# Second half of the query products and the row maxima of tiles 0 to 2 alternate by k step instead of by chunk

## The chip, the cores and the metric

The kernel runs on one core of one Trainium2 chip. The metric is the device time of that core in microseconds (us). Before the change three runs gave 780.28, 779.24 and 778.08 us, so the median is 779.24 us. TensorE multiplies, VectorE, ScalarE and GpSimd (POOL) do the elementwise work, SyncE issues all DMAs here.

## The reference, cut to what matters

Four residual blocks follow each other over 1024 tokens of 512 values. Each normalizes its input, computes, normalizes the result and adds it to the stream: a linear-memory attention, a SwiGLU feed-forward block, a causal attention with one key and value head, and a mixture of low-rank experts. The change lies in the third:

```python
qkv = hidden_states @ Wqkv
q = qkv[..., :nH * d].reshape(B, S, nH, d)
k = qkv[..., nH * d:nH * d + d]
v = qkv[..., nH * d + d:]
scores = jnp.einsum('bqhd,bkd->bhqk', q, k) * scale
...
scores = jnp.where(causal[None, None], scores + alibi[None], NEG_INF)
probs = jax.nn.softmax(scores, axis=-1)
attn = jnp.einsum('bhqk,bkd->bqhd', probs, v).reshape(B, S, H)
return attn @ Wo
```

There are 32 heads of 16 values. The reference text writes B, S = 2, 256, but the shape is taken from the input, which is 1 x 1024 x 512: eight tiles of 128 tokens.

## The kernel before, in words

Each engine has its own instruction list, written out in program order, and the lists are tied together by semaphores. An engine works its list strictly in order, so an instruction that waits holds up everything behind it on that engine. Products of 32-bit values are made of three matmuls of split halves (high times high, high times low, low times high).

The attention stage prepares queries and keys in two halves of 512 tokens. A query product is one chunk of 128 query columns for one half, called `queries(n, ks)`: n from 0 to 3 is the first half, 4 to 7 the second. It runs over four k steps of three matmuls of 128x512 each (L1497 to L1499) and goes to one of two PSUM banks in turn. ScalarE takes the high part out of the bank (`q_high`), VectorE the low part (`q_low`, L773), and SyncE moves both by DMA to their rows in `qt` (`queries_in`, L551 to L560). The bank is free for product n + 2 once `q_low(n)` is done.

The softmax needs the maximum of each row first. Tile t's scores are computed for that alone, in pieces: TensorE writes one piece to one of three PSUM banks (`s1_item`, L1488, with a mask matmul at L1491), VectorE reduces it (`row_maxima`). Tile 0 has 8 pieces of four heads (four matmuls of 128 columns and a mask of 512), tile 1 has 16 of two heads (two of 256 and a mask of 256), tile 2 has 32 of one head (one matmul of 384; VectorE adds the mask in the same instruction, L796). Tiles 0 and 1 are reduced by L800. After its last piece VectorE computes the tile's shift (L810 to L813). One more item then turns the shift on TensorE (L1482), VectorE copies it out (L819), and SyncE puts it into four rows of `qt` (`shift_rows_in`, L569). The 38 items ahead of the attention slots, 24 pieces of tiles 0 and 1, 12 of tile 2 and the turns of tiles 0 and 1, are the early items. Their order is a list of lists, written by hand in `early_maxima_order`, and TensorE and VectorE take them in this same order.

Then come the slots: for each query tile t, scores again in a transposed layout (`s2_piece`, L1574, mask L1577), exponentials on ScalarE (L1149), and the products with the values (L1586). The remaining row maxima are spread over the slots, two after each score matmul in the first ones. The first slot waits until all eight low parts are made (L1662), and the first slot of a tile waits until that tile's shift rows have landed (L1667).

SyncE's list has, in this order: the shift rows of tile 0, of tile 1, the twelve transfers of the second half's queries (256 KB each by the page), the shift rows of tile 2, and the expert weights. GpSimd splits the output weights (L1281 to L1283) as soon as the eighth query product is done.

Of the kernel before, what the change touches and what calls it, by code (L numbers as in the profile page):

```python
# [31 lines left out]
KC = HID // P  # L32
# [26 lines left out]
CHUNKS = HID // P  # L59
# [4 lines left out]
LEAD, DELAY = 3, 3  # L64
EARLY_THIRD = 12
# [51 lines left out]
def score_pieces(t):  # L117

    kw = (t + 1) * P
    out = []
    if kw <= BANK:
        n = BANK // kw
        for j in range(0, PAIRS, n):
            out += [(p, j, n, 0, kw, 0) for p in range(2)]
    else:
        rest = kw - BANK
        n = BANK // rest  # L130
        for j in range(0, PAIRS, n):
            out += [(p, j + i, 1, 0, BANK, 0) for i in range(n) for p in range(2)]
            out += [(p, j, n, BANK, rest, 1) for p in range(2)]
    return out


def early_maxima_order():

    first = [(0, n) for n in range(len(score_pieces(0)) + 1)]
    second = [(1, n) for n in range(len(score_pieces(1)))]
    third = [(2, n) for n in range(len(score_pieces(2)))]
    return [first[0:4] + second[0:2], first[4:6] + second[2:6],
            first[6:8] + second[6:10] + first[8:] + third[0:EARLY_THIRD // 2],
            second[10:] + third[EARLY_THIRD // 2:EARLY_THIRD - DELAY] + [(1, len(second))]
            + third[EARLY_THIRD - DELAY:EARLY_THIRD]]


def row_maxima_order():

    order = sum(early_maxima_order(), [])
    order += [(2, n) for n in range(EARLY_THIRD, len(score_pieces(2)))]
    for t in range(3, NT):
        items = [(t, n) for n in range(len(score_pieces(t)))]  # L160
        order += items[:DELAY] + [(t - 1, len(score_pieces(t - 1)))] + items[DELAY:]
    order.append((NT - 1, len(score_pieces(NT - 1))))
    return order


def attention_slots():
# [19 lines left out]

    start = [t * (t + 1) for t in range(NT)]
    left = row_maxima_order()[len(sum(early_maxima_order(), [])):]
    due = [left.index((t, len(score_pieces(t)))) + 1 if t >= 2 else 0 for t in range(NT)]
    done, credit = 0, 0.0  # L190
# [54 lines left out]
def build(nc, A, out):  # L245

    ctx = ExitStack()
    with ctx:
# [173 lines left out]


        early = early_maxima_order()

        last_use = 4 * batch_base[NT - 1]
# [22 lines left out]
        def span(h):  # L449
            return slice(h * SPAN, (h + 1) * SPAN)  # L450
# [4 lines left out]
        def q_high_of(n):  # L455

            return qh[:, n] if n < CHUNKS else mt_hi[:, n % CHUNKS, span(0)]

        def q_low_of(n):
            return ql[:, n] if n < CHUNKS else mt_lo[:, n % CHUNKS, span(0)]  # L460
# [14 lines left out]
        def f32(ap):  # L475
            return ap.bitcast(F32)
# [127 lines left out]
        def _(dve):  # L604
# [106 lines left out]
            for i in range(NT + 2):  # L711
# [8 lines left out]
                first, last = (HEADS_AT[i], HEADS_AT[i + 1]) if i < 3 else (0, 0)  # L720
# [50 lines left out]
            def q_low(n):  # L771
                dve.wait_ge(q_hi_ready, n + 1)
                dve.scalar_tensor_tensor(q_low_of(n), QP[n % 2], SCALE, f32(q_high_of(n)), ALU.mult, ALU.subtract)\  # L773
                   .then_inc(q_low_ready, 1)

            def k_low(h):

                dve.wait_ge(k_hi_ready, h + 1)
                r = slice(HIGH2, HIGH2 + PD)
                for p in range(2):  # L780
                    ins = dve.scalar_tensor_tensor(kt[r, p, span(h)], KVP[h][r, :], kpick[r, p:p + 1],
                                                   f32(kt[r, p, span(h)]), ALU.mult, ALU.subtract)
                ins.then_inc(k_ready, 1)
# [39 lines left out]
            def early_maxima(place):  # L823
                for item in early[place]:
                    row_maxima(*item)
# [16 lines left out]
            q_low(2)  # L842
            pre_lo(2, 7)
            q_low(3)
            for f in range(CHUNKS):
                if f == 1:
                    k_low(1)
                q_low(CHUNKS + f)
                early_maxima(f)


            def back(t, step):
# [472 lines left out]
        def _(pe):  # L1325
# [170 lines left out]
            def project(h, k, dst, w):  # L1496
                pe.matmul(dst, wkv_hi[:, k, w], mt_hi[:, k, span(h)], start=(k == 0), stop=False)  # L1497
                pe.matmul(dst, wkv_hi[:, k, w], mt_lo[:, k, span(h)], start=False, stop=False)
                return pe.matmul(dst, wkv_lo[:, k, w], mt_hi[:, k, span(h)], start=False, stop=(k == KC - 1))  # L1499

            def queries(n, ks):

                if ks[0] == 0 and n >= 2:
                    pe.wait_ge(q_low_ready, n - 1)
                f = n % CHUNKS
                for k in ks:
                    ins = project(n // CHUNKS, k, QP[n % 2], slice(f * P, (f + 1) * P))
                if ks[-1] == KC - 1:
                    ins.then_inc(q_done, 1)
# [14 lines left out]
            def early_items(place):  # L1524
                for t, n in early[place]:
                    if n < len(pieces[t]):
                        q, j, nh, k0, kw, part = pieces[t][n]
                        pe.wait_ge(q_in[(j + nh - 1) // 4], 48)
                    s1_item(t, n)

            first_half, second_half, whole = range(KC // 2), range(KC // 2, KC), range(KC)
# [25 lines left out]
            pe.wait_ge(k_ready, 1)  # L1557
            early_items(0)
            for f in range(1, CHUNKS):
                queries(CHUNKS + f, whole)  # L1560
                early_items(f)


            def s2_piece(use, t, kb, p, g):
# [165 lines left out]
```

## Time and profile before

| | |
|---|---|
| median of 3 runs | 779.24 us (778.08 to 780.28) |
| profiled execution | 778.07 us, of which span 776.2 us |
| TensorE busy | 743.3 us, 96% of the span |
| VectorE busy | 454.8 us, 59% |
| ScalarE busy | 360.7 us, 46% |
| GpSimd busy | 264.2 us, 34% |
| mean granted TensorE clock | 0.989 of full speed |

The span runs from the first to the last instruction of the one profiled execution; 1.87 us of its time lie around it. TensorE's matmuls are pipelined and their ends are modelled, so two starts in a row say more on its pace than a duration. "Idle before" in a row is the time its engine had nothing to do, with the instruction that released it. The granted clock is the share of full speed (2.4 GHz) that TensorE was allowed; 0.5 is 1.2 GHz.

### The profile page before, as it was taken

Reading aid. Unit: us, or ns where it says so; the run is one execution under the profiler, and the core shown is the slowest. Engines: PE = TensorE matmul, PEld = TensorE weight load, DVE = VectorE, ACT = ScalarE, POOL = GpSimd, SP = SyncE. Lnnn points to the kernel's source line nnn. Section 1 sums busy time; section 2 is a strip of 40 time slices with the busy share of each in tenths; the row PEclk is TensorE's granted clock in tenths of the full one; section 3 lists DMA queues with packets and bytes.
Section 4 is the critical chain, followed back from the end, with each engine's and each line's share of the span. In section 5 each row is a group of like instructions: output and inputs, shape, how many; then the busy total and the mean of one; then the engine's idle time right before and its main releaser. Section 6 shows DMA issues by size and latency. Waiting matters only on the chain.

```text
span 776.2 us, 9718 instructions
## 1 busy us (share of the span) xinstructions
PE 743.3 (96%) x3570; PEld 515.6 (66%) x3570; DVE 454.8 (59%) x1017; ACT 360.7 (46%) x606; POOL 264.2 (34%) x215
## 2 busy tenths in 40 slices
PE   6999997999999999999998899999999999999996
PEld 4568886888888788788776445655545454343884
DVE  5778775421112326411766988787887887234685
ACT  3545555433333533332420455555565666787122
POOL 2755556663367664342502101012000203021233
PEclk9999999999999999999998999999999999999999
DMA  8911001342223223210790680001000000000011
GB/s 330 368 55 69 1 1 41 114 178 96 108 82 100 100 85 102 102 42 0 122 147 12 86 122 3 1 2 53 3 1 1 2 1 1 15 0 1 1 55 54
DMA packets 15988, 51.55 MB, mean 66 GB/s; under 512 B 2435, under 2 KB 3331, under 8 KB 14534
## 3 DMA queue, kind: packets, MB, share of 16 engines
q1 hardware_dynamic: 15942, 50.95, 23.3%
q8 instruction: 28, 0.46, 0.3%
q14 instruction: 18, 0.15, 0.1%
HBM read 41.11 MB, written 2.10 MB: 56 GB/s over the span
## 4 chain that ended last, share of the span: by engine, by line
PE 71%; DVE 8%; DMA 2%; ACT 1%; POOL 1%; issue 1%; SPq 0%; POOLq 0%; DVEq 0%
PE psum L1574 8%; PE psum L1488 8%; PE psum L1586 7%; PE psum L1328 7%; PE psum L1359 7%; PE psum L1361 7%; PE psum L1360 7%; PE psum L1330 6%; PE psum L1329 6%; PE psum L1333 3%; DVE rowmax L800 3%; DVE psum L796 2%; PE psum L1577 2%; DMA qt<-shift_t 2%; PE psum L1497 1%; PE psum L1499 1%
## 5 line engine op out<-in xcount | busy, mean ns | idle before, releaser
L1149 ACT ACTIVATE probs<-psum 128x512 f32<-128x512 f32 x288 | 161.0, 603 | 92.8 <-PE psum L1574 60.1
L1168 POOL TENSOR_TENSOR rstd<-ve,mhalf 128x1 f32<-128x1 f32 x64 | 36.9, 577 | 331.0 <-DVE ve L622 322.3
L1488 PE MATMUL psum<-kt,qt 112*128 112x512 f32 (+3 forms) x384 | 131.0, 398 | 4.6 <-DVE rowmax L800 3.3
L800 DVE TENSOR_REDUCE rowmax<-psum 128x1 f32<-128x512 f32 (+2 forms) x176 | 113.2, 685 | 20.2 <-PE psum L1488 11.0
L1203 POOL TENSOR_TENSOR wf_lo<-wf_raw,wf_hi 128x1536 fp32r<-128x1536 f32 x28 | 98.1, 3503 | 74.4 <-ACT wf_hi L942 74.3
L1574 PE MATMUL psum<-qt,kt 112*128 112x512 f32 x288 | 120.5, 440 | 1.8 <-DMA qt<-shift_t 1.3
L1574 PEld LDWEIGHTS psum<-qt,kt 112*128 112x128 f32 x288 | 53.5, 190 | 61.9 <-ACT probs L1149 49.9
L694 DVE TENSOR_TENSOR hid<-silu,psum 128x512 f32<-128x512 f32 x28 | 19.2, 687 | 127.4 <-PE psum L1361 116.4
L1488 PEld LDWEIGHTS psum<-kt,qt 112*128 112x128 f32 x384 | 70.3, 194 | 30.7 <-DVE rowmax L796 9.9
L796 DVE CUSTOM_DVE_ANT_0 psum<-psum,late 128x512 f32<-128x512 f32 (+1 forms) x128 | 77.6, 647 | 19.5 <-PE psum L1488 18.5
L1359 PE MATMUL psum<-mt_hi,wf_hi 128*128 128x512 f32 x224 | 87.7, 391 | 0.3 <-PE psum L1330 0.3
L1361 PE MATMUL psum<-mt_hi,wf_lo 128*128 128x512 f32 x224 | 87.2, 389 | 0.0
L1360 PE MATMUL psum<-mt_lo,wf_hi 128*128 128x512 f32 x224 | 87.1, 389 | 0.0
L1586 PE MATMUL psum<-probs,vals 128*32 128x512 f32 x576 | 76.7, 605 | 0.7 <-ACT probs L1149 0.7
L942 ACT ACTIVATE wf_hi<-wf_raw 128x1536 fp32r<-128x1536 f32 x28 | 41.6, 1487 | 34.8 <-PE psum L1330 33.4
L942 ACT ACTIVATE hid_hi<-hid 128x512 fp32r<-128x512 f32 x28 | 17.7, 632 | 77.5 <-DVE hid L694 77.5
L1359 PEld LDWEIGHTS psum<-mt_hi,wf_hi 128*128 128x128 f32 x224 | 42.0, 188 | 9.5 <-issue 0.7
L1361 PEld LDWEIGHTS psum<-mt_hi,wf_lo 128*128 128x128 f32 x224 | 42.0, 188 | 8.9
L1360 PEld LDWEIGHTS psum<-mt_lo,wf_hi 128*128 128x128 f32 x224 | 42.1, 188 | 8.6
L1328 PE MATMUL psum<-wf_hi,hid_hi 128*128 128x512 f32 x112 | 44.1, 394 | 0.3 <-DVE hid_lo L698 0.3
L1192 POOL TENSOR_TENSOR x<-x,delta 128x512 f32<-128x512 f32 x27 | 35.2, 1304 | 25.6 <-ACT delta L960 25.6
L1330 PE MATMUL psum<-wf_hi,hid_lo 128*128 128x512 f32 x112 | 43.6, 390 | 0.0
(158 smaller groups left out, 1305.1 us busy)
## 6 DMA issues: line engine op xcount, KB each, us to landing
wf_raw<-in_wf SPq DMA_DIRECT2D x28, 768.0 KB, 4.3
wo_raw<-in_wo SPq DMA_DIRECT2D x9, 1024.0 KB, 11.3
x<-in_x SPq DMA_DIRECT2D x8, 256.0 KB, 9.6
wq_raw<-in_wq SPq DMA_DIRECT2D x8, 256.0 KB, 4.7
qt<-qh SPq DMA_DIRECT2D x8, 256.0 KB, 10.6
qt<-mt_hi SPq DMA_DIRECT2D x8, 256.0 KB, 11.9
out<-x SPq DMA_DIRECT2D x8, 256.0 KB, 2.0
we_raw<-in_we SPq DMA_DIRECT2D x4, 382.0 KB, 7.7
```

The costliest lines, as they stand in the source:

```text
L796: dve.tensor_tensor_reduce(s1_bank(use)[:, 0:kw], s1_bank(use)[:, 0:kw], late[:, BANK - kw:BANK], 1.0, -3e38, ALU.add, ALU.max, rowmax[:, ...
L800: dve.tensor_reduce(rowmax[:, b, part, q, j:j + nh], s1_bank(use)[:, 0:nh * kw].rearrange("p (h k) -> p h k", h=nh), X, ALU.max)\
L1149: act.activation(probs[:, use % P_BUFS, :], s2_bank(use), ACT.Exp).then_inc(p_ready, 1)
L1203: pool.tensor_tensor(wf_lo[:, b, :], wf_raw[:, r, :], f32(wf_hi[:, b, :]), ALU.subtract)\
L1328: pe.matmul(dst, hi, w_hi, start=first, stop=False, skip_group_check=True)
L1330: return pe.matmul(dst, lo, w_hi, start=False, stop=last, skip_group_check=True)
L1359: pe.matmul(dst, wf_hi[:, b, w], mt_hi[:, k, tok], start=(k == 0), stop=False)
L1360: pe.matmul(dst, wf_hi[:, b, w], mt_lo[:, k, tok], start=False, stop=False)
L1361: ins = pe.matmul(dst, wf_lo[:, b, w], mt_hi[:, k, tok], start=False, stop=(k == KC - 1))
L1488: ins = pe.matmul(dst[:, i * kw:(i + 1) * kw], qt[0:STK, j + i, cols(t)], kt[:, q, k0:k0 + kw], start=(i == 0), stop=not diagonal, skip_gr ...
L1574: ins = pe.matmul(dst, kt[:, p, cols(kb)], qt[0:STK, 4 * g:4 * g + 4, cols(t)], start=True, stop=not diagonal, skip_group_check=True)
L1586: ins = pe.matmul(PV[VW * g:VW * (g + 1), :], vals[:, kb, :], probs[:, (4 * batch + g) % P_BUFS, :], start=(kb == 0), stop=(kb == t), skip ...
```

## The change

The early items were in four groups: one behind each of the whole query products 4 to 7. Now there are thirteen: one behind product 4, and one behind each k step of products 5, 6 and 7. Groups hold two to four items. On VectorE the low part of product 5 now stands behind the first group of product 6, that of product 6 behind the first group of product 7, and that of product 7 behind all early items. The keys' low part (`k_low(1)`) stands behind the first group of product 5. No instruction is added or dropped, and the order of everything from the first slot on is the same; the items' order relative to each other changes a little.

```diff
@@ early_maxima_order
-    return [first[0:4] + second[0:2], first[4:6] + second[2:6],
-            first[6:8] + second[6:10] + first[8:] + third[0:EARLY_THIRD // 2],
-            second[10:] + third[EARLY_THIRD // 2:EARLY_THIRD - DELAY] + [(1, len(second))]
-            + third[EARLY_THIRD - DELAY:EARLY_THIRD]]
+    turn = (1, len(second))
+    return [first[0:2] + second[0:1],
+            second[1:4], first[2:4] + second[4:5], second[5:8], first[4:6] + second[8:9],
+            second[9:12], first[6:8] + second[12:13], second[13:15], first[8:] + second[15:],
+            third[0:3], third[3:6], [turn] + third[6:8], third[8:EARLY_THIRD]]
@@ VectorE
-            for f in range(CHUNKS):
-                if f == 1:
-                    k_low(1)
-                q_low(CHUNKS + f)
-                early_maxima(f)
+            q_low(CHUNKS)
+            early_maxima(0)
+            for f in range(1, CHUNKS):
+                for k in range(KC):
+                    early_maxima(KC * (f - 1) + k + 1)
+                    if k == 0:
+                        if f == 1:
+                            k_low(1)
+                        else:
+                            q_low(CHUNKS + f - 1)
+            q_low(2 * CHUNKS - 1)
@@ TensorE
             for f in range(1, CHUNKS):
-                queries(CHUNKS + f, whole)
-                early_items(f)
+                for k in whole:
+                    queries(CHUNKS + f, [k])
+                    early_items(KC * (f - 1) + k + 1)
```

TensorE before, from the end of product 5 (its last k step) through the first four items behind it. `mt_hi` times `wkv` is a query product, `kt,qt` with 128 columns a piece of tile 0 and with 256 a piece of tile 1, `masks` the mask on it:

```order
L1497 MATMUL psum<-mt_hi,wkv_hi 128x512
L1498 MATMUL psum<-mt_lo,wkv_hi 128x512
L1499 MATMUL psum<-mt_hi,wkv_lo 128x512
L1488 MATMUL psum<-kt,qt 128x128 x4
L1491 MATMUL psum<-masks 128x512
L1488 MATMUL psum<-kt,qt 128x128 x4
L1491 MATMUL psum<-masks 128x512
L1488 MATMUL psum<-kt,qt 128x256 x2
L1491 MATMUL psum<-masks 128x2x128
L1488 MATMUL psum<-kt,qt 128x256 x2
L1491 MATMUL psum<-masks 128x2x128
```

TensorE after, from a k step of product 5 (the second) through the items behind it and into the third:

```order
L1504 MATMUL psum<-mt_hi,wkv_hi 128x512
L1505 MATMUL psum<-mt_lo,wkv_hi 128x512
L1506 MATMUL psum<-mt_hi,wkv_lo 128x512
L1495 MATMUL psum<-kt,qt 128x128 x4
L1498 MATMUL psum<-masks 128x512
L1495 MATMUL psum<-kt,qt 128x128 x4
L1498 MATMUL psum<-masks 128x512
L1495 MATMUL psum<-kt,qt 128x256 x2
L1498 MATMUL psum<-masks 128x2x128
L1504 MATMUL psum<-mt_hi,wkv_hi 128x512
L1505 MATMUL psum<-mt_lo,wkv_hi 128x512
L1506 MATMUL psum<-mt_hi,wkv_lo 128x512
```

Before, twelve query matmuls stood in a row and then six pieces; now three query matmuls are followed by three pieces. The lines have moved by seven (those of the slots by eight).

TensorE before, the last of the early items and the first slot (`ident,shift` is the turn of tile 1's shift, 384 columns a piece of tile 2, `qt,kt` the first score matmul of the slots):

```order
L1488 MATMUL psum<-kt,qt 128x256 x2
L1491 MATMUL psum<-masks 128x2x128
L1488 MATMUL psum<-kt,qt 128x384 x3
L1482 MATMUL psum<-ident,shift 64x128
L1488 MATMUL psum<-kt,qt 128x384 x3
L1574 MATMUL psum<-qt,kt 128x512
```

TensorE after, the same place, from the turn on:

```order
L1489 MATMUL psum<-ident,shift 64x128
L1495 MATMUL psum<-kt,qt 128x384 x2
L1504 MATMUL psum<-mt_hi,wkv_hi 128x512
L1505 MATMUL psum<-mt_lo,wkv_hi 128x512
L1506 MATMUL psum<-mt_hi,wkv_lo 128x512
L1495 MATMUL psum<-kt,qt 128x384 x4
L1582 MATMUL psum<-qt,kt 128x512
L1585 MATMUL psum<-masks 128x512
```

The turn and eight of the twelve pieces of tile 2 now stand ahead of the last k step; four pieces stand between that step and the first slot.

VectorE before, from the low part of product 7 (L773) to the first of tile 2's pieces behind tile 1's shift (L810 to L813); `late` marks a piece of tile 2:

```order
L773 SCALAR_TENSOR_TENSOR mt_lo<-psum,mt_hi 128x512
L800 TENSOR_REDUCE rowmax<-psum 128x2 x6
L810 TENSOR_TENSOR wshift<-w,rowmax 128x32
L812 CAST shift<-wshift 128x2x16
L813 TENSOR_TENSOR shift<-wshift,shift 128x2x16
L796 ISA psum,rowmax<-psum,late 128x384
L796 ISA rowmax 128x1
```

VectorE after, the low part of product 7 (now L774) with the last early piece ahead of it and the first piece of the slots behind it:

```order
L797 ISA psum,rowmax<-psum,late 128x384
L797 ISA rowmax 128x1
L774 SCALAR_TENSOR_TENSOR mt_lo<-psum,mt_hi 128x512
L797 ISA psum,rowmax<-psum,late 128x384
L797 ISA rowmax 128x1
```

The low part of product 7 stood ahead of the last six reductions of tile 1 and six pieces of tile 2; it now stands behind every early item.

## Rows read from the trace of the kernel before

**Rows 1.** TensorE's waits, 396 to 440 us: waited for, us in total, times, longest.

```profile
PE psum L1488 <- DVE rowmax L800: 3.3, 7, 1.0
```

**Rows 2.** Busy us of each engine (instructions), granted clock, DMA share, GB/s, by stage.

```profile
396.90:431.10 34.20, 28.59 (x137) 21.36 (x136) 26.09 (x57) 1.91 (x5) 7.39 (x8) 0.90 0.39 52
431.10:461.20 30.10, 28.55 (x133) 14.51 (x132) 26.69 (x92) 16.95 (x28) 0.00 (x0) 0.94 0.95 128
461.20:776.20 315.00, 302.63 (x1614) 174.40 (x1614) 222.20 (x575) 174.75 (x325) 51.29 (x67) 0.99 0.04 13
```

**Rows 3.** TensorE, start us, us, line, shape, count, idle before it.

```profile
399.92 0.47 PE L1497 MATMUL psum<-mt_hi,wkv_hi 128*128 128x512 f32 x1
...
402.77 0.56 PE L1488 MATMUL psum<-kt,qt 112*128 112x128 f32 x4
...
403.84 0.59 PE L1488 MATMUL psum<-kt,qt 112*128 112x256 f32 x2
...
405.03 0.47 PE L1488 MATMUL psum<-kt,qt 112*128 112x256 f32 x2 [0.48 <-DVE rowmax L800]
405.35 0.28 PE L1491 MATMUL psum<-masks 128*128 128x256 bf16 x1
...
422.38 0.48 PE L1488 MATMUL psum<-kt,qt 112*128 112x256 f32 x2
...
422.74 0.49 PE L1488 MATMUL psum<-kt,qt 112*128 112x256 f32 x2
...
429.55 0.30 PE L1482 MATMUL psum<-ident,shift 128*64 128x128 f32 x1 [1.79 <-DVE rowmax L796]
...
431.09 0.53 PE L1574 MATMUL psum<-qt,kt 112*128 112x512 f32 x1
...
461.21 0.50 PE L1574 MATMUL psum<-qt,kt 112*128 112x512 f32 x1 [1.33 <-DMA qt<-shift_t]
```

**Rows 4.** VectorE from the fifth query product's low part to the slots, same columns.

```profile
396.94 0.69 DVE L773 SCALAR_TENSOR_TENSOR mt_lo<-psum,mt_hi 128x512 fp32r<-128x512 f32 x1 [5.41 <-ACT mt_hi L942]
397.54 3.67 DVE L800 TENSOR_REDUCE rowmax<-psum 128x4 f32<-128x512 f32 x6
401.25 1.41 DVE L781 SCALAR_TENSOR_TENSOR kt<-psum,kpick,kt 32x512 fp32r<-32x512 f32 x2
...
410.85 1.28 DVE L800 TENSOR_REDUCE rowmax<-psum 128x4 f32<-128x512 f32 x2
...
412.72 2.48 DVE L800 TENSOR_REDUCE rowmax<-psum 128x2 f32<-128x512 f32 x4
415.11 0.28 DVE L819 CAST shift_t<-psum 64x128 fp32r<-64x128 f32 x1
415.65 0.57 DVE L796 CUSTOM_DVE_ANT_0 psum<-psum,late 128x384 f32<-128x384 f32 x1 [0.26 <-PE psum L1488]
...
418.71 0.14 DVE L796 DVE_READ_ACCUMULATOR2_ANT rowmax<- 128x1 f32 x1
...
427.24 0.96 DVE L810 TENSOR_TENSOR wshift<-w,rowmax 128x32 f32<-128x32 f32 x1
...
430.38 0.28 DVE L819 CAST shift_t<-psum 64x128 fp32r<-64x128 f32 x1
```

**Rows 5.** SyncE's DMA issues: start us, us, line, transfer, count.

```profile
433.25 0.61 SPq L557 DMA_DIRECT2D qt<-mt_hi  x1
...
447.30 2.47 SPq L569 DMA_DIRECT2D qt<-shift_t  x4
```

**Rows 6.** The chain that ended last, 420 to 520 us: start us, us, what.

```profile
449.19 11.98 DMA qt<-shift_t
```

**Rows 7.** Two-microsecond windows, columns as in rows 2.

```profile
412.00:414.00 2.00, 1.33 (x9) 0.87 (x7) 1.90 (x7) 0.00 (x0) 0.00 (x0) 1.00 0.00 0
414.00:416.00 2.00, 1.70 (x6) 0.90 (x4) 1.74 (x4) 0.00 (x0) 0.00 (x0) 0.53 0.00 0
...
432.00:434.00 2.00, 2.00 (x7) 1.46 (x6) 1.60 (x7) 1.83 (x3) 0.00 (x0) 0.50 0.07 14
```

## The prediction

> **What bounds the kernel now.** I read four views. The busy times by stage come first [rows 2]. In the stretch that the change touches, from the fifth query product's low part to the first slot, TensorE is busy 28.59 of 34.20 us and VectorE 26.09. Neither is full, so the two take turns. After 461.2 us TensorE is busy 302.63 of 315.00 us: it is the bound there, and whatever brings it to that point earlier should reach the end of the kernel whole. In between, from 431.1 to 461.2, both are near full (28.55 and 26.69 of 30.10) while the DMA share is 0.95.
>
> Second, TensorE's waits [rows 1]: in the early stage seven waits for the reductions, 3.3 us in all. One more is 1.79 us long, for tile 1's shift [rows 3]. That is only some 5 us and looks like all there is to win. Busy time hides the rest: the other engine's list shows it.
>
> Third, VectorE in order of time [rows 4]. It had waited 5.41 us for the fifth product, then works off six pieces in 3.67 us, then waits for the next product, and so on. 34.20 less 26.09 leaves 8.1 us idle. While TensorE runs twelve query matmuls, VectorE has nothing to reduce; while VectorE works off a group, TensorE has at most three banks to fill and then waits. The reader is to see the alternation, not one wait.
>
> Fourth, the chain that ended last [rows 6]: the four shift rows of tile 2 took 11.98 us from issue to landing, and TensorE stood 1.33 us until 461.21 for them [rows 3]. They were queued behind the twelve transfers of the second half's queries, whose issue began at 433.25 [rows 5]. A gain before the slots is worth nothing if this transfer doesn't come earlier too.
>
> **The change: VectorE's work.** The same instructions run, so I sum them at their pace in the trace [rows 4].
> - Four low parts at 0.60 (396.94 to 397.54): 2.4 us.
> - 24 reductions of tiles 0 and 1. Six take 397.54 to 401.25 less 0.04, so 0.61 each: 14.7.
> - The keys' low part: 1.4.
> - Two shifts. The two reductions from 410.85 would let the next start at 412.07, and it starts at 412.72: 0.65 each, 1.3. (Tile 1's shift cost more, its first step alone 0.96 at 427.24, while GpSimd was splitting weights. GpSimd starts after the last query product, and the shift now comes before that, so I take the small price for both.)
> - Two copies of a shift with the semaphore behind them, 415.11 to 415.65, so 0.5 each: 1.0.
> - Twelve pieces of tile 2. Six take 415.65 to 418.85, at 0.52 each: 6.2.
>
> The sum is 27.0 us.
>
> **TensorE's work.** A k step is a quarter of 399.92 to 402.77, 0.71 us. Twelve: 8.5. A piece of tile 0 is half of 402.77 to 403.84, 0.54. Eight: 4.3. A piece of tile 1 is 422.38 to 422.74, 0.36. Sixteen: 5.8. For a piece of tile 2 I take the 0.25 that its 384 columns against the 512 of the former suggest. Twelve: 3. Two turns are small. Together about 22 us at full clock [rows 3]. VectorE has the longer list, and by group it is also nearly even: three pieces of tile 1 with their k step are 0.71 + 1.08 = 1.79 us on TensorE against 1.83 on VectorE. So VectorE should run almost without a break.
>
> **How much break remains.** Three banks let TensorE be three pieces ahead. Follow one round. VectorE frees a bank at time 0; two results lie ready and the third goes into the freed bank, so it wants the fourth at 3 x 0.61 = 1.83 us. TensorE is released about 0.2 us after the bank is free. (An estimate: the copy at 415.11 ends at 415.39 and the piece behind it starts 0.26 later [rows 4].) It makes the third, of tile 1, in 0.36, then the k step, 0.71, and then starts the fourth, whose bank has long been free and whose mask ends 0.60 after its start (405.03 to 405.63 [rows 3]). That is 1.87 us, and a waking delay comes on top: a break of 0 to 0.2. Where that piece is one of tile 0, I add 0.2. A group that VectorE enters behind a low part, the keys or a shift has no break, since these leave 0.6 to 1.4 us of room. The pieces of tile 2 want a bank every 3 x 0.52 = 1.56 us against about 1.7, a break of 0.15. Over the twelve groups I take 1.2 us. The bounds are 0 (all hidden) and 12 x 0.71 = 8.5 us (no k step hidden at all); I take a value near the low end because the six reductions at 397.54 ran without a break.
>
> **The end of the stage.** The change moves a wait here. The first slot waits for the low part of product 7, which now stands behind all early items on VectorE, and behind that wait stand TensorE's whole slots and ScalarE's exponentials, which need them. TensorE stands about 2 us: three pieces at 0.52 and 0.60 for the low part. VectorE's sum holds this already. So TensorE starts the slots at 396.94 + 27.0 + 1.2 + 0.2 (release) = 425.3, where it was 431.09 [rows 3]: 5.8 us earlier.
>
> **The transfers behind it.** SyncE issues tile 1's shift rows and then the twelve transfers. They began 2.87 us after the copy of tile 1's shift (430.38 to 433.25) [rows 4, 5]. That copy now has itself (0.5), six pieces of tile 2 (3.1) and one low part (0.6) between its start and the end of VectorE's list, so it comes at 396.94 + 27.0 + 1.2 - 4.2 = 420.9. The transfers begin at 423.8, 9.4 us earlier. The order on the queue is the same, so tile 2's rows, landed at 461.2 [rows 6], can land at 451.8; their own issue, 447.30 before, moves to 441.5, so the queue in front of them still decides. TensorE reaches tile 2's slots at 461.21 - 1.33 - 5.8 = 454.1. That is 2.3 us after the landing, and the wait of 1.33 us goes. What is late next is TensorE itself. GpSimd's weights (their split starts with the last query product) also come earlier, and nothing waited for them.
>
> **Sum.** 5.8 + 1.3 = 7.1 us. The profiled execution was 778.07 us, 776.2 of span and 1.87 around it, and would come to 771.0; it stood 1.17 below the median of the runs shown, so the forecast for the median is 779.24 - 7.1 = 772.1 us.
>
> **The clock, weighed.** TensorE's granted clock fell to 0.53 in the window 414 to 416, after a window in which it was busy 1.33 of 2 us, and it was 0.50 again at 432 to 434, after the 1.79 us wait [rows 7, 3]. In the new order a group of tile 1 keeps TensorE at work for 1.79 of every 1.83 to 2 us, which is more than in the window before the fall. At the end of the stage it stands about 2 us, so I expect the second fall where it was, as the slots begin; their pace before already held it, and it costs nothing new. The Trainium skill, in TensorE: Matmul & The Clock Gate, section A second HAM failure mode: psum-queue depth-cycling, describes a kernel that cycles through PSUM banks, where TensorE stands briefly between groups so often that the clock swings between its two levels. That speaks against this change. By my sum the time is 772.1, by that rule 782 (the third rival); this trace agrees so far as the fall at 414 came where TensorE was short of banks.
>
> **Rivals.**
> - *More breaks.* The bank handshake exposes half of each k step, 12 x 0.36 = 4.3 us instead of 1.2. For it speaks that my count of one bank's round comes out level with what VectorE wants, so that any delay that I have not seen shows in full. Against it, that the seven waits for reductions are TensorE's, with VectorE busy meanwhile [rows 1]. Gain 7.1 - 3.1 = 4.0, time 775.2.
> - *The transfer wait stays.* If the transfers take longer once they lie beside the rest of the early stage, or start late because of the copy, tile 2's slots still wait 1.3 us or more. Gain 5.8, time 773.4. The margin of 2.3 us speaks against it.
> - *The clock falls in the middle of the stage.* Then a group of tile 1 costs TensorE twice 1.79 = 3.6 us against VectorE's 1.83, a loss of 1.75 each, and one of tile 2, twice (0.71 + 0.75) = 2.9 against 1.56, a loss of 1.35. It eats the gain of 5.8 and turns the sign once it holds in four to five groups. From the fourth group on (five of the first kind and four of the second) it is 8.8 + 5.4 = 14.2, less some 4 us in which VectorE's own list has other work: 10, so 10 - 7.1 = 3 us slower than before, 782. Against it: the first fall came only at 414, after groups that kept TensorE busier than 1.33 of 2 us.
> - *The slots gain as well.* Before, VectorE was some 2 us behind when the slots began (0.47 and three pieces at 0.52 after 430.38 end at 432.4), now it is level. If the clock stays up there, the VectorE-bound first slots start their work up to 1.3 us earlier still: gain 8.4, time 770.8. The 0.50 at 432 to 434 speaks against it.
>
> **Chances.** The forecast 0.52, more breaks 0.17, the transfer wait 0.11, the slots gain as well 0.15, the clock 0.05. Eight in ten lie between 769.8 (the slots gain, with fewer breaks) and 776.3 (more breaks, 1.1 worse than worked out). A measurement of this kernel can tell 0.3%, 2.3 us, from no change: faster means under 776.9. All cases but the clock's and the tail of more breaks are there: faster 0.90, same 0.06, slower 0.04.
>
> **What the profile after would show.** VectorE's idle time between 396.9 and the first slot falls from 8.1 to about 1.5 us. The first slot starts at 425, a good 2 us after the last early piece on TensorE. The seven waits for reductions become more but shorter. The first of the twelve transfers is issued at about 423.8, and tile 2's shift rows land before 454 with no wait on TensorE. Everything after is the same as before, about 7 us earlier. I am wrong if VectorE has breaks of over 0.3 us in most groups, if the clock is at 0.5 anywhere between 400 and 420, or if the wait for the shift rows stands again before tile 2's slots.

## The result

The changed kernel took 772.04 us in the median of 6 runs (771.11 to 773.84), the kernel before 778.86, measured beside it (778.08 to 781.01, 6 runs). The ratio is 0.9907 with a 95% interval of 0.9886 to 0.9929: 6.8 us faster by the medians, against a forecast of 7.1. The profiled execution took 773.18 us, 770.8 of it span. Run again later it gave 770.22 us against 779.12, ratio 0.9889 (0.9865 to 0.9913). In what follows two executions are left out of the ratios, one of the kernel before at 2858.78 us and one of the kernel called "before, tail moved" at 2499.18.

The busy times by stage of the changed kernel, columns as in rows 2. The first stage starts with the fifth product's low part on VectorE and ends with the first slot, the second ends with the first slot of tile 2:

```profile
397.92:428.24 30.32, 25.76 (x136) 19.58 (x136) 26.93 (x62) 1.88 (x4) 2.74 (x4) 0.94 0.49 65
428.24:455.70 27.46, 27.24 (x132) 13.68 (x133) 24.53 (x85) 16.59 (x28) 4.64 (x5) 1.00 1.05 143
455.70:770.80 315.10, 302.66 (x1617) 174.37 (x1615) 222.87 (x577) 175.08 (x326) 51.44 (x67) 0.99 0.04 12
```

TensorE's waits from 396 to 440 us, answering [rows 1]:

```profile
PE psum L1495 <- DMA qt<-ql: 1.5, 1, 1.5
...
PE psum L1495 <- DVE rowmax L801: 0.5, 1, 0.5
```

The waits for the reductions of tiles 0 and 1 have shrunk from seven, 3.3 us in all, to one of 0.5.

Against [rows 2]: the early stage takes 30.32 us where it took 34.15 (396.94 to 431.09), the first slots 27.46 where they took 30.12, the rest 315.10 where 461.21 to 776.2 was 314.99. So 3.8 us came from the early stage, 2.7 from the slots of tiles 0 and 1, and nothing behind that gave or took anything. The stage began 0.98 us later in this execution, at 397.92, which lies ahead of all that changed; 3.83 + 2.66 - 0.98 - 0.11 is the span's 5.4.

VectorE of the changed kernel, start us, us, line, count, idle time before it in brackets:

```profile
397.92 0.69 DVE L774 SCALAR_TENSOR_TENSOR mt_lo<-psum,mt_hi 128x512 fp32r<-128x512 f32 x1 [5.40 <-ACT mt_hi L949]
...
407.77 3.93 DVE L801 TENSOR_REDUCE rowmax<-psum 128x4 f32<-128x512 f32 x6 [0.32 <-PE psum L1498]
...
413.65 0.69 DVE L801 TENSOR_REDUCE rowmax<-psum 128x4 f32<-128x512 f32 x1 [1.23 <-PE psum L1498]
414.70 0.69 DVE L801 TENSOR_REDUCE rowmax<-psum 128x4 f32<-128x512 f32 x1 [0.36 <-PE psum L1498]
...
417.27 1.29 DVE L801 TENSOR_REDUCE rowmax<-psum 128x2 f32<-128x512 f32 x2 [0.61 <-PE psum L1498]
...
429.16 0.57 DVE L797 CUSTOM_DVE_ANT_0 psum<-psum,late 128x384 f32<-128x384 f32 x1 [1.02 <-PE psum L1495]
```

The alternation of [rows 4] is gone: after 397.92 VectorE works without a break of over 0.4 us until 412.4; then it idles 1.23 us before 413.65, 0.36 before 414.70 and 0.61 before 417.27. TensorE of the changed kernel, same columns:

```profile
412.72 0.66 PE L1495 MATMUL psum<-kt,qt 112*128 112x128 f32 x4 [1.52 <-DMA qt<-ql]
...
428.24 0.47 PE L1582 MATMUL psum<-qt,kt 112*128 112x512 f32 x1 [1.63 <-DVE mt_lo L774]
...
429.13 0.39 PE L1582 MATMUL psum<-qt,kt 112*128 112x512 f32 x1
...
430.12 0.39 PE L1582 MATMUL psum<-qt,kt 112*128 112x512 f32 x1
...
431.15 0.40 PE L1582 MATMUL psum<-qt,kt 112*128 112x512 f32 x1
...
455.70 0.48 PE L1582 MATMUL psum<-qt,kt 112*128 112x512 f32 x1
```

At 412.72 TensorE had waited 1.52 us for a transfer: the low part of the first half's query chunk 3, which the last two pieces of tile 0 read. The forecast has no such term. The granted clock then fell, as the two-microsecond windows show (granted clock third from the right):

```profile
412.00:414.00 2.00, 1.28 (x9) 1.26 (x9) 0.77 (x2) 0.00 (x0) 0.00 (x0) 0.91 0.18 23
414.00:416.00 2.00, 2.00 (x8) 1.62 (x9) 1.54 (x6) 0.00 (x0) 0.00 (x0) 0.50 0.02 6
428.00:430.00 2.00, 1.76 (x8) 1.14 (x9) 0.98 (x4) 0.98 (x1) 1.92 (x3) 1.00 0.72 145
```

It is full again when the slots begin, where it was 0.50 before [rows 7]. A clock of 0.5 between 400 and 420 us is one of the forecast's three signs of being wrong, and this trace has it; where it came from is worked out below. The last wait of the forecast is there, 1.63 us before 428.24 for the low part of product 7, and the wait for tile 2's shift rows is gone: 455.70 has no bracket. SyncE's issues, answering [rows 5]:

```profile
427.44 0.61 SPq L558 DMA_DIRECT2D qt<-mt_hi  x1
...
443.38 2.47 SPq L570 DMA_DIRECT2D qt<-shift_t  x4
```

The first of the twelve transfers comes 29.5 us behind the stage's start, not the 26.9 of the forecast.

### The profile page after: what moved, and what is told of

Same layout as the page of the kernel before. It is cut to its first block, busy times and chain, and to the rows that moved or that the text cites. A ratio compares the mean times of both kernels' runs of the same rounds, so it can differ in the third digit from the quotient of the medians.

```text
span 770.8 us, 9718 instructions
## 1 busy us (share of the span) xinstructions
PE 740.6 (96%) x3570; PEld 513.1 (67%) x3570; DVE 451.4 (59%) x1017; ACT 360.7 (47%) x606; POOL 265.7 (34%) x215
## 4 chain that ended last, share of the span: by engine, by line
PE 82%; DVE 8%; POOL 3%; DMA 3%; issue 2%; ACT 1%; SPq 0%; POOLq 0%; DVEq 0%
PE psum L1335 10%; PE psum L1337 9%; PE psum L1336 9%; PE psum L1582 8%; PE psum L1495 8%; PE psum L1594 8%; PE psum L1366 7%; PE psum L1368 7%; PE psum L1367 7%; PE psum L1340 4%; DMA qt<-ql 3%; DVE psum L797 2%; POOL wo_raw L1217 2%; PE psum L1585 2%; DVE rowmax L801 2%
## 5 line engine op out<-in xcount | busy, mean ns | idle before, releaser
L797 DVE CUSTOM_DVE_ANT_0 psum<-psum,late 128x512 f32<-128x512 f32 (+1 forms) x128 | 77.5, 647 | 18.2 <-PE psum L1495 17.3
## 6 DMA issues: line engine op xcount, KB each, us to landing
wo_raw<-in_wo SPq DMA_DIRECT2D x9, 1024.0 KB, 12.5
```

The lines of the kernel that those rows point to most:

```text
L797: dve.tensor_tensor_reduce(s1_bank(use)[:, 0:kw], s1_bank(use)[:, 0:kw], late[:, BANK - kw:BANK], 1.0, -3e38, ALU.add, ALU.max, rowmax[:, ...
```

## Experiments

All times below are taken with the stage's start (the fifth product's low part on VectorE) at zero, since the start itself moved between 395.97 and 397.92 us from execution to execution. The medians and ratios are of all runs of a kernel, stage and slots of its one traced execution. "Stage" is until the first slot, "slots" from there to tile 2's first slot.

| kernel | median us (kernel before beside it) | ratio, 95% interval | stage | slots | sum |
|---|---|---|---|---|---|
| before | 779.24 | | 34.15 | 30.12, 1.33 of it waiting | 64.27 |
| changed | 772.04 (778.86) | 0.9907, 0.9886 to 0.9929 | 30.32 | 27.46 | 57.78 |
| changed again | 770.22 (779.12) | 0.9889, 0.9865 to 0.9913 | 27.85 | 27.48 | 55.33 |
| bias rows later | 770.32 (779.12) | 0.9879, 0.9857 to 0.9901 | 27.84 | 28.51 | 56.35 |
| low part first | 769.71 (779.12) | 0.9881, 0.9853 to 0.9909 | 27.13 | 27.59 | 54.72 |
| before, tail moved | 778.82 (779.12) | 0.9983, 0.9967 to 0.9998 | 36.42 | 28.69 | 65.11 |
| before, wait filled | 779.38 (779.05) | 1.0005, 0.9991 to 1.0019 | 36.11 | 29.97, 1.89 of it waiting | 66.08 |
| two k steps | 771.47 (779.05) | 0.9900, 0.9879 to 0.9921 | 28.89 | 28.40 | 57.29 |
| transfers held | 778.22 (779.05) | 0.9985, 0.9967 to 1.0004 | 27.99 | 33.88, 6.21 of it waiting | 61.87 |
| chunk 3 late | 771.90 (779.05) | 0.9900, 0.9875 to 0.9925 | 30.97 | 27.46 | 58.43 |
| both edits | 769.05 (779.04) | 0.9868, 0.9843 to 0.9893 | 27.10 | 27.57 | 54.67 |

The theory after the first result was that a wait on the first half's transfers had cost the early stage some 2 us, and that the clock at the start of the slots had given 1.3 back. The rivals were breaks by the bank handshake (one engine waiting for the other to free or fill a bank) for the first and VectorE's smaller backlog for the second.

### The changed kernel again

> The changed kernel once more, for a second trace. In the first, TensorE waited 1.5 us for the low part of query chunk 3 before the pieces of tile 0 that read it, and the clock was at 0.50 right after. Theory A (the wait belongs to the new order: the first half's transfers end after these pieces are reached): a wait of 0.5 to 2.5 us at the same place again, the stage from the fifth product's low part on VectorE to the first slot 29.5 to 31 us. Theory B (one slow execution of the transfers): no wait there, the stage about 28.4 us as forecast. Time by either 771 to 773.

By stage, columns as above:

```profile
395.97:423.82 27.85, 24.43 (x136) 18.50 (x136) 26.65 (x62) 1.88 (x4) 2.74 (x4) 1.00 0.53 68
423.82:451.30 27.48, 27.25 (x133) 13.69 (x133) 24.53 (x85) 16.60 (x28) 4.66 (x5) 1.00 1.04 141
451.30:766.40 315.10, 302.65 (x1617) 174.36 (x1615) 222.94 (x577) 175.10 (x326) 51.44 (x67) 1.00 0.04 12
```

And VectorE:

```profile
395.97 0.69 DVE L774 SCALAR_TENSOR_TENSOR mt_lo<-psum,mt_hi 128x512 fp32r<-128x512 f32 x1 [5.41 <-ACT mt_hi L949]
...
405.82 3.94 DVE L801 TENSOR_REDUCE rowmax<-psum 128x4 f32<-128x512 f32 x6 [0.33 <-PE psum L1498]
...
415.20 0.19 DVE L811 TENSOR_TENSOR wshift<-w,rowmax 128x32 f32<-128x32 f32 x1
...
423.04 0.69 DVE L774 SCALAR_TENSOR_TENSOR mt_lo<-psum,mt_hi 128x512 fp32r<-128x512 f32 x1
```

And the last score matmul of the slots ahead of tile 2:

```profile
450.13 0.50 PE L1582 MATMUL psum<-qt,kt 112*128 112x512 f32 x1
```

There is no wait for chunk 3 and no fall of the clock, and the stage takes 27.85 us against a forecast of 28.4. VectorE is busy 26.65 of them. The shift of tile 1 now costs its first step 0.19 us (415.20) instead of 0.96 [rows 4]; GpSimd starts only at 420.92, behind it. So theory B held for this execution: VectorE stands 1.2 us of the stage, small gaps between instructions included. The 1.52 us wait and the slow clock behind it are the difference between the two traces of one kernel. The median, 770.22, is below the 771 to 773 that both theories gave; of its six runs three took 768.7 to 769.3 us, the traced one among them, and three 771.1 to 772.6.

Part of the stage's gain is the clock's, which the forecast doesn't say. In the kernel before it was 0.53, 0.50, 0.50 and 0.76 in the four two-microsecond windows from 414 us on, and product 7 ran in that time. Its first matmul, the first one behind it, and VectorE's low part of it:

```profile
417.90 0.63 PE L1497 MATMUL psum<-mt_hi,wkv_hi 128*128 128x512 f32 x1
...
422.09 0.41 PE L1488 MATMUL psum<-kt,qt 112*128 112x256 f32 x2
```

```profile
422.92 0.69 DVE L773 SCALAR_TENSOR_TENSOR mt_lo<-psum,mt_hi 128x512 fp32r<-128x512 f32 x1 [4.07 <-ACT mt_hi L942]
```

The twelve matmuls took 4.19 us, where product 5 took 2.85 (399.92 to 402.77) [rows 3]. So 1.3 of the 4.07 us for which VectorE waited here are the slow clock, and in the second trace of the changed kernel the clock is 1.00 over the whole stage. By these rows some 5 of the 6.3 us come from the order itself. No run has the old order at full clock there, so this split is argued and not shown.

What varied is when chunk 3 lands. It landed 10.8 us after the stage's start in the kernel before (issued at 392.15, 15.6 us to land), 12.5 in this trace (391.17, 17.3 us) and 14.7 in the first trace of the changed kernel (393.14, 19.5 us). All these transfers are issued ahead of the changed code. The eight traces that issue them in this order, with the old or the new early stage, have landings of chunk 3 from 10.8 to 14.7 us.

### The bias rows later

> The changed kernel with the transfers of the second half's bias rows (512 KB) and key rows issued behind the shift rows of tile 0 instead of ahead of them, so that they don't lie beside the last transfers of the first half's queries. Theory A (the early stage is lengthened by the transfer of chunk 3, which shares the DMA engines with these rows): the low part of chunk 3 lands 1.5 to 3.3 us earlier, no wait of TensorE for it, no fall of the clock near 413, stage 28.4 to 29 us, time 1.5 to 2 us less than the changed kernel. Rival (the transfers are served in order of issue, so what stands behind doesn't matter): the same wait and the same time.

```diff
+            shift_rows_in(0)
             bias_rows_in(1)
             key_rows_in(1)
-            shift_rows_in(0)
```

The stage took 27.84 us, without a wait for chunk 3. But neither had the unedited kernel's second trace one, and the medians are level (770.32 and 770.22), so the stage and the time don't tell the two answers apart. The landings do. Chunk 3 landed 10.0 us into the stage, 4.2 behind chunk 2; in the eight traces with the rows ahead it landed 5.8 to 6.6 us behind chunk 2. The run with both edits, below, has 3.4: there chunk 2 was late (7.1 us into the stage; 7.3 to 8.2 in the four traces with the rows in their old place and a transfer wait), and chunk 3 still landed at 10.5. With the bias rows ahead of chunk 3 (chunk 3 late, below) it is 8.4. So the rows do hold chunk 3 up, by 2 to 3 us from behind it.

The run showed one thing more. The score matmuls of the first slots:

```profile
423.85 0.47 PE L1582 MATMUL psum<-qt,kt 112*128 112x512 f32 x1 [1.63 <-DVE mt_lo L774]
...
424.74 0.40 PE L1582 MATMUL psum<-qt,kt 112*128 112x512 f32 x1
...
425.93 0.63 PE L1582 MATMUL psum<-qt,kt 112*128 112x512 f32 x1
...
427.45 0.63 PE L1582 MATMUL psum<-qt,kt 112*128 112x512 f32 x1
```

They are 0.89, 1.19 and 1.52 us apart, with the durations of the slow clock (0.63 instead of 0.40), where the changed kernel has 0.89, 0.99 and 1.03. The slots took 1.03 us more. The run with both edits, below, has the rows in the same place and 27.57 us in the slots, so the rows are not what costs it; the clock fell in one execution and not in the other.

### The low part first

> The changed kernel with VectorE's low part of product 7 ahead of the last group of early items (four pieces of tile 2) instead of behind it. It takes the 1.6 us wait of TensorE before the first slot apart: if what counts is only that the low part stands last, TensorE starts the slots up to 1.6 us earlier and the time falls by 0.5 to 1 us. If VectorE's list as a whole is the bound through the first slots, its sum is the same, the first slot starts earlier but its pieces wait for VectorE, and the time stays within 0.5 us. A loss is possible through VectorE's wait for ScalarE's high part, some 0.5 us.

```diff
                 for k in range(KC):
+                    if (f, k) == (CHUNKS - 1, KC - 1):
+                        q_low(2 * CHUNKS - 1)
                     early_maxima(KC * (f - 1) + k + 1)
...
-            q_low(2 * CHUNKS - 1)
```

```profile
424.70 0.41 PE L1496 MATMUL psum<-kt,qt 112*128 112x384 f32 x1 [1.28 <-DVE rowmax L797]
424.98 0.47 PE L1583 MATMUL psum<-qt,kt 112*128 112x512 f32 x1
```

The wait of 1.63 us before the first slot is gone, but a wait of 1.28 us stands one place earlier, before the last piece of tile 2 at 424.70, since VectorE now makes the low part (and waits 0.47 us for ScalarE) while the banks are full. The stage is 0.72 us shorter, the slots 0.11 longer. By time it is 0.5 us against the changed kernel measured beside it, less than the two intervals can tell apart. VectorE took up the last four pieces only at 423.94, so at 0.52 each it was still 1.0 us behind when the slots began at 424.98. That they hardly lengthened speaks against VectorE's backlog as the main reason for their gain.

### The transfer wait by itself

> The kernel before with nothing but the transfers of query product 7 issued behind the shift rows of tile 2. It gives the price of the transfer wait alone, without any change of the early stage. Theory (my sum): the shift rows of tile 2 land some 6 us earlier, TensorE's wait of 1.33 us for them goes, everything behind moves by that: 1.3 us faster than before. Rival (the wait covers other work that then waits instead): 0 to 0.5 us faster, with a new wait of about a microsecond within the next 10 us.

```diff
-            for n in range(CHUNKS, 2 * CHUNKS):
+            for n in range(CHUNKS, 2 * CHUNKS - 1):
                 queries_in(n)
             for t in range(2, NT):
                 shift_rows_in(t)
                 if t == 2:
+                    queries_in(2 * CHUNKS - 1)
```

The last score matmul ahead of tile 2 and tile 2's first, in the kernel before (the second is 461.21 in [rows 3]) and here:

```profile
458.47 0.49 PE L1574 MATMUL psum<-qt,kt 112*128 112x512 f32 x1
```

```profile
461.58 0.50 PE L1575 MATMUL psum<-qt,kt 112*128 112x512 f32 x1
...
462.75 0.48 PE L1575 MATMUL psum<-qt,kt 112*128 112x512 f32 x1
```

The slots took 28.69 us instead of 30.12, 1.4 less, with no wait for the shift rows; the ratio 0.9983 is 1.3 us with an interval of 0.2 to 2.6. At the place of the wait it is 1.6: the step into tile 2 took 2.74 us before and takes 1.17 here, as in the changed kernel (450.13 to 451.30). The price in the forecast, 1.33, was about right. The trace of this run also has waits in the old order that the first trace did not have:

```profile
400.00 0.66 PE L1489 MATMUL psum<-kt,qt 112*128 112x128 f32 x4 [1.32 <-DMA qt<-ql]
...
405.40 0.66 PE L1489 MATMUL psum<-kt,qt 112*128 112x128 f32 x4 [0.29 <-DMA qt<-ql]
...
434.06 0.63 PE L1575 MATMUL psum<-qt,kt 112*128 112x512 f32 x1
```

Two waits for the low parts of chunks 1 and 2, 1.32 and 0.29 us. The next experiment's trace has 1.16 and 0.16 at the same places. So the wait on the first half's transfers is no product of the new order: of three traces of the old early order two have it, at chunks 1 and 2, and of eight of the new order three have it, at chunk 3 (1.52, 0.31, and 2.17 where it was provoked). The stage of the old order took 36.42 and 36.11 us in those two, against 34.15 without.

### The wait of TensorE filled

> The kernel before with seven more matmuls of 112x512 into an unused PSUM bank, put on TensorE ahead of the turn of tile 1's shift, where it waits 1.8 us anyway; their result is used by nothing. From the first slot to tile 2's slots the kernel before takes 28.7 us without the transfer wait, the changed kernel 27.5. Theory C (the clock, at 0.50 over the first three score matmuls of the slots before, costs that 1.2 us): with the wait filled the clock stays at 1.00 there, the first three steps between score matmuls take 2.9 us instead of 4.0 and tile 2's slots are reached up to 1.1 us earlier. But there the transfer wait takes back what is won, so the time is the kernel before's within 0.5 us, and the wait for the shift rows grows to about 2.4 us. Theory D (VectorE's backlog costs it): the first steps stay at 4.0 us even at full clock.

```diff
                 for t, n in early[place]:
+                    if (t, n) == (1, len(pieces[1])):
+                        pe.wait_ge(k_ready, 2)
+                        for _ in range(7):
+                            pe.matmul(BG, qt[0:STK, 0, cols(2)], kt[:, 0, span(0)], start=True, stop=True)
```

The first slots of the kernel before, continuing from 431.09 in [rows 3]:

```profile
434.05 0.63 PE L1574 MATMUL psum<-qt,kt 112*128 112x512 f32 x1
...
435.13 0.39 PE L1574 MATMUL psum<-qt,kt 112*128 112x512 f32 x1
```

And of this run:

```profile
431.87 0.30 PE L1482 MATMUL psum<-ident,shift 128*64 128x128 f32 x1 [0.22 <-DVE rowmax L796]
...
433.42 0.40 PE L1578 MATMUL psum<-qt,kt 112*128 112x512 f32 x1
...
436.70 0.39 PE L1578 MATMUL psum<-qt,kt 112*128 112x512 f32 x1
...
460.09 0.50 PE L1578 MATMUL psum<-qt,kt 112*128 112x512 f32 x1
...
463.39 0.51 PE L1578 MATMUL psum<-qt,kt 112*128 112x512 f32 x1 [1.89 <-DMA qt<-shift_t]
```

Three steps between score matmuls take 4.04 us before and 3.28 here (433.42 to 436.70); the changed kernel takes 2.91 (428.24 to 431.15). To leave the transfer wait out, I count to the last score matmul ahead of tile 2: it starts 27.38 us into the slots before (458.47), 26.67 here (460.09) and 26.31 in the changed kernel's second trace (450.13). So keeping the clock at 1.00 is worth 0.7 us, and 0.4 is left, nearly all of it in the first step (1.22 us here, 0.89 there). It may be VectorE's backlog, but the run with the low part first had one of 1.0 us and lost 0.1, so the 0.4 stays open. In the new order the same fall of the clock cost more: 28.51 us with the bias rows later against 27.48. I had expected the clock to be nearly all of it; it is 0.7 to 1.0 of 1.1. As expected, the kernel gained nothing: what was won went into the wait for tile 2's shift rows, 1.89 us at 463.39 instead of 1.33.

### Two k steps at a time

> The changed kernel with TensorE alternating by two k steps and two groups instead of one and one; VectorE's list is the same. Theory (the gain is VectorE's idle time, and it is hidden as far as three banks reach over the query matmuls): two k steps are 1.42 us, so the round of a bank is 0.7 us longer than VectorE's 1.83, a break of 0.5 to 0.8 us in most of the six pairs. Stage 29.5 to 31.5 us against 27.9, time 1.5 to 3.5 us above the changed kernel of the same call. Rival (grain doesn't matter once the items are spread): stage and time within 0.5 us of the changed kernel.

```diff
-                for k in whole:
-                    queries(CHUNKS + f, [k])
+                for k in (0, 2):
+                    queries(CHUNKS + f, [k, k + 1])
                     early_items(KC * (f - 1) + k + 1)
+                    early_items(KC * (f - 1) + k + 2)
```

VectorE's two breaks of over 0.2 us in the stage:

```profile
400.83 1.89 DVE L801 TENSOR_REDUCE rowmax<-psum 128x2 f32<-128x512 f32 x3 [0.70 <-PE psum L1498]
...
410.46 1.88 DVE L801 TENSOR_REDUCE rowmax<-psum 128x2 f32<-128x512 f32 x3 [0.81 <-PE psum L1498]
```

The stage takes 28.89 us, 1.04 more than with one k step, and the slots 28.40, with the clock at 0.50 in the window 428 to 430. I had expected 29.5 to 31.5: I counted a break in most of the six pairs, and only two had one, since a low part, the keys or a shift stand at the others. By time it is 1.2 us slower than the changed kernel, which was measured at another time, by ratio 0.9900 against 0.9889, which can't be told apart. One k step is better in the trace, but most of the gain is there with two.

### The transfers held back

> The changed kernel with SyncE holding the twelve transfers of the second half's queries back until the sixth score matmul of the slots is done, so that they start about 34 us after the fifth product's low part on VectorE instead of 27.2, near the 36.3 of the kernel before. Theory (a gain ahead of the slots counts only as far as the transfers ahead of tile 2's shift rows come earlier as well): the early stage is unchanged at 27.9 us, tile 2's shift rows land about 28 us after the transfers' start, TensorE waits 5 to 7 us for them, and of the gain over the kernel before only 1 to 3 us remain. Rival (the transfers are hidden anyway): time as the changed kernel, 770 to 771.

```diff
+            sp.wait_ge(s2_done, 6)
             for n in range(CHUNKS, 2 * CHUNKS):
                 queries_in(n)
```

The first of the twelve transfers, on SyncE:

```profile
430.72 0.61 SPq L558 DMA_DIRECT2D qt<-mt_hi  x1
```

TensorE at the first slot and at tile 2's:

```profile
425.10 0.47 PE L1583 MATMUL psum<-qt,kt 112*128 112x512 f32 x1 [1.63 <-DVE mt_lo L775]
...
458.98 0.80 PE L1583 MATMUL psum<-qt,kt 112*128 112x512 f32 x1 [6.21 <-DMA qt<-shift_t]
```

The stage is as short as in the changed kernel, and 6.21 us are lost at tile 2's shift rows. Of the gain, 0.8 us are left by the medians, which is no more than the uncertainty. The granted clock also stayed at 0.50 until 464 us behind this wait, and the part behind tile 2's first slot took 2.3 us more than the usual 315.1. From the start of the transfers to tile 2's slots it is 28.3 us here and 28.0 before (433.25 to 461.21). This is the gate that the forecast had named.

### Chunk 3 late on purpose

> The changed kernel with the second half's bias rows (512 KB) issued ahead of the transfers of query chunk 3 instead of behind them, so that chunk 3 lands later on purpose. In one trace of the changed kernel TensorE waited 1.5 us for that chunk and the clock was at 0.50 over the 3 us behind it, and the stage took 30.3 us instead of 27.9. Theory (wait and clock together make that difference): chunk 3 lands up to 3.4 us later, TensorE waits 1.5 to 3.5 us for it, the clock falls behind the wait, the stage takes 30.5 to 32.5 us, time 2.5 to 4.5 us above the changed kernel's. Rival (the rows share the engines but don't hold chunk 3 up): stage 27.9, no wait, same time.

```diff
-            for n in range(CHUNKS):
+            for n in range(CHUNKS - 1):
                 queries_in(n)
             bias_rows_in(1)
+            queries_in(CHUNKS - 1)
             key_rows_in(1)
```

```profile
413.07 0.66 PE L1496 MATMUL psum<-kt,qt 112*128 112x128 f32 x4 [2.17 <-DMA qt<-ql]
...
428.59 0.47 PE L1583 MATMUL psum<-qt,kt 112*128 112x512 f32 x1 [1.63 <-DVE mt_lo L775]
```

TensorE waited 2.17 us, the clock was 0.50 in the window 414 to 416, and the stage took 30.97 us. That is 3.1 more than without the wait: 2.17 is the wait, and 0.9 is left, which goes with the slow clock behind it. In the first trace 1.52 of the 2.5 us are the wait and 1.0 is left. The time, 1.7 us over the changed kernel's second median, is below the 2.5 to 4.5 that I had expected; the trace's own difference is 3.1, and it is of the slowest of the four runs (774.1 us).

### Both edits

> The changed kernel with both edits that could help it: the low part of product 7 ahead of the last group on VectorE, and the second half's bias and key rows issued behind tile 0's shift rows. Theory (the low part's place is worth the 0.6 us that the trace of that edit alone showed, and the rows' place takes away the wait for query chunk 3 in the executions in which the first half's transfers are slow): stage 27.1 us without a wait for chunk 3, tile 2's slots reached 54.7 us after the stage begins, time 769 to 770, with less spread than the changed kernel's. Rival (the rows between the two sets of shift rows delay the twelve transfers or take the same engines later): the slots take about a microsecond more, as in the trace with the rows' edit alone, and the time is 770 to 771.

```profile
423.09 0.40 PE L1583 MATMUL psum<-qt,kt 112*128 112x512 f32 x1
```

Stage 27.10, slots 27.57, together 54.67, and 769.05 us, the lowest median of all. It beats the kernel before by 1.3% and the changed kernel's two medians by 1.2 and 3.0 us; the intervals of the ratios (0.9843 to 0.9893 and 0.9865 to 0.9913) overlap, so the second is likely, not shown. The rival's microsecond in the slots didn't come. There is no wait for chunk 3, although chunk 2 was as late as in the traces that have one.

## Why the prediction came out right, and where it missed, point by point

- *What bounds the stage.* Right. VectorE's idle time was the gain. It was 8.1 us of 34.2 and is 1.2 of 27.85 in the trace without a transfer wait. Some 1.3 us of it were product 7 at half clock, which the forecast leaves unsaid.
- *VectorE's sum, 27.0 us.* Right: in that trace its list runs from 395.97 to the end of the low part at 423.65, 27.7 us with its breaks.
- *Breaks, 1.2 us.* A little high: 27.7 less 27.0 leaves 0.7 us. TensorE's waits for the reductions became shorter, as forecast, but fewer and not more: two for tiles 0 and 1 in that trace where there had been seven.
- *The first slot 28.4 us into the stage.* 27.85 without the transfer wait, 30.32 in the profiled execution. The step that failed is the first half's queries, which stand in no term of my sum: I left out that the new order reads chunk 3 some 13.1 us into the stage (409.10 in the second trace), while it lands between 10.8 and 14.7, and my list of unknown costs should have had it. It costs 2.5 us with the clock in the first trace. But it is no cost of the new order alone, since the old order waits on the same transfers: without any such wait the stage went from 34.15 to 27.85 us, and with waits of over 1 us from 36.1 or 36.4 to 30.3 or 31.0.
- *The second fall of the clock costs nothing new.* Wrong in a way that helped: the clock stayed at full at the start of the slots in six of the eight traces with the new early order (it fell with the bias rows later and with two k steps). I called the other outcome a rival with a chance of 0.15. It is worth 0.7 to 1.0 us of the 1.1 that the slots gained besides the transfer wait; the rest is open. That rival's time, 770.8, is nearer to the second median, 770.22, than my 772.1 is.
- *The transfer wait, 1.3 us.* About right in size (1.4 by the slots, 1.6 at its place) and right in condition: the transfers started 27.2 us into the stage (forecast 26.9) in the second trace. The margin of 2.3 us was not there. In the second trace the last of tile 2's rows were issued near 440.9 and took 10.4 us, so they landed 0.2 us or less before 451.30. TensorE came earlier than I forecast, and the rows did not.
- *Nothing lost behind.* Right: from tile 2's first slot to the end it is 315.0 us before and 314.9 to 315.2 in every trace that had no long wait ahead of it.
- *The clock in the middle of the stage.* The rival didn't come from the banks. The clock fell there in two of the eight traces, behind the transfer waits of 1.52 and 2.17 us. With three banks in turn and waits of at most 0.45 us between groups, the granted clock of the stage was 1.00 in the second trace. The section A second HAM failure mode: psum-queue depth-cycling of the Trainium skill's TensorE: Matmul & The Clock Gate tells of a clock that swings because TensorE stands briefly between groups of matmuls; the second trace shows no such swing.

The 7.1 us came out as 6.8, and that it came so near is in part luck. In the two traced executions the way to tile 2's first slot became 6.5 us shorter: 7.1, less 2.5 for a wait that I hadn't seen, and 1.3 + 0.5 more than forecast at the slots and in the stage. Two misses of opposite sign nearly cancelled. The gain between the traces without that wait is 8.9 us (64.27 less 55.33), and the second measurement gives as much by the medians (779.12 less 770.22). How many of the untraced runs behind the medians had the wait, before or after the change, isn't known.

## What to carry to other kernels

Where a producer and a consumer take turns through a few buffers, add up the consumer's list, not the producer's waits: the waits showed 5 us and the idle time 8. Then cut the other work into pieces that the buffers can cover, and follow the first transfer behind the stage, since the gain ends where that transfer starts. And for every operand that is read at a new moment, compare its landing with that moment over several traces, because one trace shows one landing. Here a transfer issued behind it, of rows that nothing in the stage waits for, added 2 to 3 us to the landing.

## What was unexpected of the hardware

The landing of the same transfer, issued 4.8 us before the stage's start each time, moved by 4 us between executions (10.8, 12.5 and 14.7 us into the stage). The 512 KB of bias rows, issued right behind it, held it up by 2 to 3 us. The granted clock at the start of the slots was 0.50 or 1.00 after the same wait of 1.63 us and with the same order on TensorE and VectorE (the run with the bias rows moved against the changed kernel). With one wait of 1.52 or 2.17 us in the middle of dense work the clock fell to 0.50, and the stage became longer by the wait and 0.9 to 1.0 us more.
